# First stage of a two-layer graph attention kernel: three fp32r products of high and low parts, and edge scores computed by TensorE

### Which function is being tuned?

```python
def _L0_gnn_ref(x, edge_index, W, att_src, att_dst, bias):   # N 3125, E 50000, H 4, C 256, D_IN 1024
    xp = (x @ W).reshape(N, H, C)
    a_src = jnp.einsum('nhc,hc->nh', xp, att_src)
    a_dst = jnp.einsum('nhc,hc->nh', xp, att_dst)
    ...
    e = jax.nn.leaky_relu(a_src[src] + a_dst[dst], NEG_SLOPE)
    ... # softmax over the edges of each dst, weighted sum of xp[src], bias, relu

h = jnp.maximum(_layernorm(x, axis=-1), 0.0)
x = x + _L0_gnn_ref(h, edge_index, L0_gnn_W, L0_gnn_att_src, L0_gnn_att_dst, L0_gnn_bias)
h = jnp.maximum(_layernorm(x, axis=-1), 0.0)
x = x + _L1_gnn_ref(h, L1_gnn_W, L1_gnn_a, src, dst)
```

### Which lines change?

W0 is split into `w_high` (rounded to fp32r by ScalarE) and `w_low` (the rest, by VectorE), and so is each transposed tile. Each float32 product becomes three fp32r products. The product's PSUM tensor is single, the transposes' is double. Before the first tile, TensorE transposes W0 and multiplies it with the attention vectors, which gives a 1024x8 matrix, also kept in two parts. The scores of a tile are then 24 products with 8 columns each, and ScalarE copies them out; VectorE's eight sums per tile are gone. Some buffers share memory.

```diff
             def multiply(i, part):
                 k = i % 2
                 pe.wait_ge(hT_done, 2 * i + part + 1)
-                if i >= 2:
-                    pe.wait_ge(xp_copied, i - 1)
+                pe.wait_ge(low_done, 2 * i + part + 1)
+                if i >= 1:
+                    pe.wait_ge(xp_copied, i)
+                elif part == 0:
+                    pe.wait_ge(va0_kept, 2)
                 for c in range(part * half, (part + 1) * half):
+                    if i == 0:
+                        pe.wait_ge(w_split, c + 1)
                     for f in range(2):
-                        last = pe.matmul(mm[k][:, f * HALF:(f + 1) * HALF], hT[k][:, c, :],
-                                         w_sb[:, c, f * HALF:(f + 1) * HALF], start=c == 0, stop=c == KC - 1)
+                        cols = slice(f * HALF, (f + 1) * HALF)
+                        pe.matmul(mm[:, cols], hT_high[k][:, c, :], w_high[:, c, cols], start=c == 0, stop=False)
+                        pe.matmul(mm[:, cols], hT_high[k][:, c, :], w_low[:, c, cols], start=False, stop=False)
+                        last = pe.matmul(mm[:, cols], hT_low[k][:, c, :], w_high[:, c, cols],
+                                         start=False, stop=c == KC - 1)
...
+            def score(i):
+                k = i % 2
+                pe.wait_ge(att_kept if i == 0 else scores_kept, 1 if i == 0 else 3 * i)
+                for c in range(KC):
+                    pe.matmul(scores, hT_high[k][:, c, :], va0[:, c, 0, :], start=c == 0, stop=False)
+                    pe.matmul(scores, hT_high[k][:, c, :], va0[:, c, 1, :], start=False, stop=False)
+                    last = pe.matmul(scores, hT_low[k][:, c, :], va0[:, c, 0, :], start=False, stop=c == KC - 1)
+                last.then_inc(scored, 1)
+
+            def turn_w(c, k):
...
+                for n in range(half):
+                    b = k * half + n
+                    last = pe.transpose(tp[k][:, n * P:(n + 1) * P], w_sb[:, c, b * P:(b + 1) * P],
+                                        ident[:, :])
+                last.then_inc(wT_turned, 1)
+
+            def apply_att(c, k):
+                pe.wait_ge(wT_kept, 2 * c + k + 1)
+                by_head = va_sums.rearrange("p (k j h) -> p k h j", k=KC, j=2)
+                for n in range(half):
+                    b = k * half + n
+                    last = pe.matmul(by_head[:, c, b // 2, :], wT[k][:, n * P:(n + 1) * P], att_cols[:, :, b],
+                                     start=b % 2 == 0, stop=b % 2 == 1, skip_group_check=True)
+                last.then_inc(wT_used, 1)
...
             for i in range(TILES):
                 if i + 1 < TILES:
                     transpose_h(i + 1, 0)
...
                 multiply(i, 1)
+                score(i)
```

ScalarE:

```diff
+            def keep_turned_w(c):
+                for k in range(2):
+                    act.wait_ge(wT_turned, 2 * c + k + 1)
+                    if c >= 1:
+                        act.wait_ge(wT_used, 2 * (c - 1) + k + 1)
+                    act.activation(wT[k][:, :], tp[k][:, :], ACT.Copy).then_inc(wT_kept, 1)
+
+            def round_w(c):
+                act.wait_ge(w_in[c], 16)
...
+                act.activation(w_high[:, c, :], w_sb[:, c, :], ACT.Copy).then_inc(w_rounded, 1)
+
+            def keep_scores(i):
+                act.wait_ge(scored, i + 1)
+                act.activation(a_src[:, i, :], scores[:, 0:H], ACT.Copy).then_inc(scores_kept, 1)
+                act.activation(a_dst[:, i, :], scores[:, H:2 * H], ACT.Copy).then_inc(scores_kept, 1)
+                act.activation(row[i % 2][:, D:D + H], scores[:, 0:H], ACT.Copy).then_inc(scores_kept, 1)
...
-            statistics(1)
-            normalise(1)
+            for c in range(KC):
+                keep_turned_w(c)
+                round_w(c)
+                if c == half - 1:
+                    statistics(1)
+                    normalise(1)
+            act.wait_ge(wT_used, 2 * KC)
+            act.activation(va0[:, :, 0, :], va_sums.rearrange("p (k s) -> p k s", k=KC), ACT.Copy).then_inc(va0_kept, 1)
```

VectorE:

```diff
-            def score(i):
...
-                for h in range(H):
-                    for j in range(2):
-                        dve.tensor_tensor_reduce(out=prod[:, :], in0=row[k][:, h * C:(h + 1) * C],
-                                                 in1=att_bc[:, j, h * C:(h + 1) * C], scale=1.0, scalar=0.0,
-                                                 op0=ALU.mult, op1=ALU.add, accum_out=asd[k][:, j, h:h + 1])\
-                            .then_inc(scored, 1)
...
+            def split_h(i, k):
+                dve.wait_ge(hT_done, 2 * i + k + 1)
+                part = slice(k * half, (k + 1) * half)
+                dve.tensor_tensor(hT_low[i % 2][:, part, :].rearrange("p k n -> p (k n)"), tp[k][:, :],
+                                  hT_high[i % 2][:, part, :].bitcast(F32).rearrange("p k n -> p (k n)"),
+                                  ALU.subtract).then_inc(low_done, 1)
+
+            def split_w(c):
+                dve.wait_ge(w_rounded, c + 1)
+                dve.wait_ge(wT_turned, 2 * c + 2)
+                dve.tensor_tensor(w_low[:, c, :], w_sb[:, c, :], w_high[:, c, :].bitcast(F32),
+                                  ALU.subtract).then_inc(w_split, 1)
...
             split_edges()
+            for k in range(2):
+                split_h(0, k)
+            for c in range(half):
+                split_w(c)
             rescale(1)
             first_rows()
+            for c in range(half, KC):
+                split_w(c)
+            split_va()
             fields()
             for c in chunks_of(-1):
                 rank_chunk(c)
-            dve.wait_ge(weights_in, 16 * (KC + 2))
             for i in range(TILES):
                 for c in chunks_of(i - 3):
                     keep_run(c)
                 for c in chunks_of(i - 2):
                     spread_chunk(c)
+                if i + 1 < TILES:
+                    split_h(i + 1, 0)
                 if i + 2 < TILES:
                     rescale(i + 2)
+                if i + 1 < TILES:
+                    split_h(i + 1, 1)
...
-                score(i)
```

More of the change, by code:

```diff
@@ L189, in sem, with eb @@
             return nc.alloc_semaphore("p_" + name)
-        w_sb = sb("w0_sb", [P, KC, D])
-        att_bc = sb("att_bc", [P, 2, D])
+        with ExitStack() as early:
+            def eb(name, shape, dt=F32):
+                return early.enter_context(nc.sbuf_tensor(name, shape, dt))
+            w_sb = eb("w0_sb", [P, KC, D])
+            eb("w0_high_part", [P, KC // 2, D])
+            d_i = eb("d_i", [EQ, LEN], I32)
+            s_i = eb("s_i", [EQ, LEN], I32)
+            pack = eb("pack", [EQ, LEN], I32)
+            part_i = [eb(f"part_i{k}", [EQ, LEN], I32) for k in range(3)]
+            sw_f = eb("sw_f", [EQ, LEN])
+            pay_f = eb("pay_f", [EQ, LEN])
+        w_low = sb("w0_low", [P, KC, D], F32R)
+        w_high = sb("w0_high", [P, KC, D], F32R)
+        att_rows = sb("att_rows", [2 * KC, P])
+        att_cols = sb("att_cols", [P, 2, KC])
+        va0 = sb("w0_att", [P, KC, 2, 2 * H], F32R)
         xt = [sb(f"xt{k}", [P, D]) for k in range(2)]
         ht = [sb(f"ht{k}", [P, D]) for k in range(2)]
-        hT = [sb(f"hT{k}", [P, KC, P]) for k in range(2)]
+        hT_high = [sb(f"hT_high{k}", [P, KC, P], F32R) for k in range(2)]
+        hT_low = [sb("hT_low0", [P, KC, P], F32R)]
+        with ExitStack() as early:
+            wT = [early.enter_context(nc.sbuf_tensor(f"wT{k}", [P, HALF], F32)) for k in range(2)]
+        hT_low.append(sb("hT_low1", [P, KC, P], F32R))
         row = [sb(f"row_l0_{k}", [P, ROW0]) for k in range(2)]
@@ L203, in lists_and_project @@
         nbias = [sb(f"nbias_l0_{k}", [P, 1]) for k in range(2)]
-        prod = sb("prod", [P, C])
-        asd = [sb(f"asd{k}", [P, 2, H]) for k in range(2)]
         eps = sb("eps", [P, 1])
-        d_i = sb("d_i", [EQ, LEN], I32)
-        s_i = sb("s_i", [EQ, LEN], I32)
-        pack = sb("pack", [EQ, LEN], I32)
         tail_pack = sb("tail_pack", [TAIL_ROWS // 2, 2 * PULL], I32)
-        part_i = [sb(f"part_i{k}", [EQ, LEN], I32) for k in range(3)]
         last16 = sb("last16", [EQ, EJ, P // PULL], BF16)
         win16 = sb("win16", [EQ, LEN], BF16)
-        sw_f = sb("sw_f", [EQ, LEN])
-        pay_f = sb("pay_f", [EQ, LEN])
-        last_bc = sb("last_bc", [NWP, EPAD // PULL], BF16)
         chunk = [sb(f"chunk{k}", [NWP, CW], BF16) for k in range(AHEAD)]
@@ L231, in lists_and_project @@
         pulled = sb("pulled", [NWP, CAP], I32)
[L232 to L236, removed]
+        lines = sb("lines", [NWP, 5 * CAP])
         junk = sb("junk", [NWP, CAP], BF16)
@@ L271, in lists_and_project @@
         va = sb("va", [P, 2 * KC])
-        va_rows = sb("va_rows", [2 * KC, P])
-        tp = ctx.enter_context(nc.psum_tensor("tp", [P, HALF], F32))
         nought = ctx.enter_context(nc.psum_tensor("nought", [P, HALF], F32))
```

(103 more changed lines are left out.)

### Where does the old version spend its time?

The page is one execution under the profiler, slowest core; times in us unless marked ns, Lnnn a source line. Parts: engine busy times, 40 slices in busy tenths (PEclk is TensorE's granted clock), DMA queues, the critical chain, the costliest instruction groups (busy, mean ns, idle before and its releaser), DMA issues. The chain is left out here.

```text
span 2001.6 us, 27577 instructions
## 1 busy us (share of the span) xinstructions
PE 1569.2 (78%) x10293; PEld 821.1 (41%) x10293; DVE 1261.7 (63%) x2895; ACT 448.7 (22%) x768; POOL 1042.7 (52%) x1060
## 2 busy tenths in 40 slices
PE   4896999888157887777777787259888898998996
PEld 2453444443033444344433444015444444444454
DVE  4999999997337777777777778443444333344442
ACT  3332333221002112211222112122122122221221
POOL 1121212212647677767777761367677676676730
PEclk9897999998558777878778878569999999999998
DMA  7322323221779999999999995599999999999961
GB/s 237 92 83 70 87 87 104 87 83 59 297 289 341 364 379 377 383 366 385 376 377 380 375 371 181 200 410 376 366 360 353 362 362 359 350 366 345 356 238 48
DMA packets 170579, 554.46 MB, mean 277 GB/s; under 512 B 32196, under 2 KB 37179, under 8 KB 170081
## 3 DMA queue, kind: packets, MB, share of 16 engines
q0 software_dynamic: 128128, 417.93, 56.4%
q1 hardware_dynamic: 38708, 121.44, 17.6%
q10 hardware_dynamic: 3600, 13.24, 1.8%
HBM read 547.51 MB, written 53.52 MB: 300 GB/s over the span
## 5 line engine op out<-in xcount | busy, mean ns | idle before, releaser
L1101 POOL DMA_INDIRECT ring<-layer_rows,idx x360 | 399.6, 1110 | 195.0 <-issue 87.2
L1651 POOL DMA_INDIRECT ring<-layer_rows,idx x360 | 375.8, 1044 | 169.2 <-issue 97.3
L587 PE MATMUL mm<-w_sb,hT 128*128 128x512 f32 x800 | 361.9, 606 | 0.0
L1231 PE MATMUL acc<-ring,weight 128*32 128x256 f32 (+1 forms) x3600 | 344.9, 483 | 11.9 <-issue 5.9
L1713 PE MATMUL acc<-ring,weight 128*32 128x512 f32 x1600 | 211.2, 623 | 36.2 <-issue 34.2
L587 PEld LDWEIGHTS mm<-w_sb,hT 128*128 128x128 f32 x800 | 153.0, 197 | 174.3 <-issue 174.3
L1231 PEld LDWEIGHTS acc<-ring,weight 128*32 128x32 f32 (+1 forms) x3600 | 155.8, 138 | 147.6 <-issue 113.9
L1819 DVE TENSOR_TENSOR hT_low<-tp_l,hT_high 128x512 fp32r<-128x512 f32 x50 | 34.6, 692 | 248.3 <-issue 200.8
L466 POOL CAST row_l<-asd 128x4 bf16<-128x4 f32 x25 | 4.7, 189 | 336.2 <-DVE asd L676 336.2
L1745 PE MATMUL mm_l<-w_high,hT_high 128*128 128x512 f32 x400 | 169.5, 424 | 6.4 <-issue 4.6
L1747 PE MATMUL mm_l<-w_high,hT_low 128*128 128x512 f32 x400 | 161.9, 405 | 6.3 <-issue 5.9
(11 more groups left out here) (273 smaller groups left out, 2353.9 us busy)
## 6 DMA issues: line engine op xcount, KB each, us to landing
layer_rows<-row_l ACTq DMA_DIRECT2D x25, 517.0 KB
layer_rows<-row_l SPq DMA_DIRECT2D x25, 514.0 KB
x<-xb SPq DMA_DIRECT2D x25, 512.0 KB
x1t<-x SPq DMA_DIRECT2D x25, 512.0 KB
xt<-in_x_dram SPq DMA_DIRECT2D x24, 512.0 KB
xb<-in_x_dram SPq DMA_DIRECT2D x24, 512.0 KB
own<-layer_rows SPq DMA_DIRECT2D x24, 512.0 KB
out_dram<-y SPq DMA_DIRECT2D x24, 512.0 KB
```

Of the source, the lines that this page charges most:

```text
L587: last = pe.matmul(mm[k][:, f * HALF:(f + 1) * HALF], hT[k][:, c, :], w_sb[:, c, f * HALF:(f + 1) * HALF], start=c == 0, stop=c == KC - 1)
L1101: pool.indirect_dma_start(out=ring[:, t % 2, blocks(c), :][:, q, :], out_offset=None, in_=table0, in_offset=bass.IndirectOffsetOnAxis(ap=i ...
L1231: last = pe.matmul(acc[t % 2][k * n:(k + 1) * n, h, :], by[:, k, h, :], ring[:, t % 2, blocks(c), h * C:(h + 1) * C][:, k, :], start=c == ...
L1651: pool.indirect_dma_start(out=fetched(t, c)[:, q, :], out_offset=None, in_=table1, in_offset=bass.IndirectOffsetOnAxis(ap=idx, axis=0), bo ...
```

### How fast was the old version?

| what | before |
| --- | --- |
| median of 3 runs | 2009.69 us (2007.54 to 2012.29) |
| the profiled execution: time, span | 2002.9 us, 2001.6 us |
| first product of the first stage begins | 26.03 us |
| last product of the first stage ends | 498.3 us (484.33 + 13.96) |
| first 100 us: PE busy, DVE busy, clock | 62.22, 69.35, 0.91 |
| float32 products with W0 (L587) | x800, 361.9 us, mean 606 ns |
| score sums (L676) | x200, 84.8 us, mean 424 ns; read of the accumulator 81 ns each |
| scans of the chunks on DVE (L772) | x28, 108.8 us, mean 3887 ns |
| copy of transposes by ACT (L519), 128x512 | 593 ns |
| copy of a product by ACT (L527), 128x1024 | 1011 ns |
| subtraction that makes a low part in the third stage (L1819), 128x512 | x50, mean 692 ns |
| DVE waits for `last_bc` to land, then reads it (L705) | begins at 35.26 us, 6.75 us |

### Did it help?

New time over old: 1.0031, so close to no change.

The changed kernel took 2014.44 us in the median of 34 runs, the kernel before 2008.67 us in 34 runs beside them. The ratio is 1.0031 with a 95% interval of 1.0016 to 1.0046: the change makes the kernel slower by about 6 us. I had forecast 1996 us, and faster with a chance of 0.70.

What follows compares the result with a forecast made beforehand. PE was to become the first stage's limit: first product near 48 us, fourth tile near 100, 22 tiles of 17.2 us, ending at 486 instead of 498. Sum: 10 to 20 us less, 1996 us, range 1978 to 2016.

Steps and rivals of the forecast that it cites:

- the tile that I took as the base: First stage, kernel before: a tile read as without waits at full clock, 16.9 us on PE (297.75 to 314.63).
- VectorE is the limit before and the change relieves it: First stage: DVE, busy 95 of 100 us, sets the pace and falls from about 19 to 16.5 us a tile.
- A tiny score product costs about 0.12 us, 2.9 us a tile: First stage on PE: 24 tiny score products, each with its own load of weights, add 2.9 us a tile.
- The way I named to the slower side: A tiny product costs 0.19 us, a tile 19 us; kernel ends at 2025 us; slower by over 0.2% had chance 0.20.
- TensorE needs 17.2 us a tile at full clock, as before: First stage: fp32r products save 2.5 us, scores add 2.9 us, so PE needs about 17.2 us and becomes the limit.
- With few waits left, the clock stays near 1: First stage: PE's clock, 0.90 before, should stay near 1 with few waits for DVE left.
- The front gets 22 us longer, bound by ScalarE and by VectorE's split: Before the first tile: ACT's copies and rounding and DVE's late split of W0 move the first product from 26 to 48 us.
- The fourth tile starts near 100 us and 22 tiles of 17.2 us follow, to 486 us: First stage: three tiles wait for low parts; the rest end at 478, or 486 with dips and waits, instead of 498.
- Later stages stay as they are: Behind the first stage: the later stages keep their time, and the tail of the first stage hardly changes.

Runs made afterwards that it cites:

- ten more runs: The changed kernel as it is, run once more beside the kernel before: ratio 1.0045, median 2008.94 us against 2000.45.
- the four experiments: Changed kernel with scores spread 0.9932, short preparation 0.9977, three score products 0.9835, fp32r with scores back on VectorE 1.0149; ratios to the kernel before.
- another run: The changed kernel with three score products behind each chunk's six large products instead of 24 in one block: ratio 0.9932 to the kernel before.

### Why was the prediction wrong?

**The main cause.** The change takes work from VectorE, which was the limit of the first stage, and gives TensorE more time per tile than the cheaper products save, until TensorE is the limit itself; and it makes TensorE start 35.5 us later. Per tile without waits TensorE needed 15.66 us before and needs 17.27 us after: the three fp32r products save 2.5 us, the 24 score products cost 2.6 us, and the low clock that follows their block costs 1.5 us. The mean tile still falls from 18.9 to 18.0 us: over the 25 tiles TensorE is busy 24.3 us longer and idle 46.0 us less, as its waits for VectorE (47.1 us) are gone. That gives back 21.7 us over 25 tiles and 4.5 us in the tail, against the 35.5 us of the start. The first stage ends 9.3 us later, and the kernel takes 0.31% more time (0.16 to 0.46%; 0.45% in ten more runs).

**What failed in the forecast.** Two steps: the clock of TensorE, which was to stay near 1 and was 0.89, and the start, which was to come at 48 us and came at 61.5. Together they put the end of TensorE's work in this stage at 512.7 instead of 486 us. A third error hid a part of this: the tile that I took as the base held a stretch at the low clock itself. With the scores spread among the large products, and so with a clock of 0.98, the kernel took 1995 us, nearly the 1996 of the forecast. This does not confirm the forecast: in that run, too, the first product came 11 us later than forecast (58.93 us), and a tile took 15.68 and not 17.2 us; the two deviations nearly cancel.

Point by point:

- *VectorE is the limit before and the change relieves it.* Right. DVE's busy time fell from 95 to 84 us in the stretch from 100 to 200 us, and from 18.0 to 15.1 us a tile in the mean from 100 to 450 us (forecast: about 19 to 16.5). With fp32r products but the scores left on VectorE the kernel took 1.0149 of the time before, with 65.8 us of waits of TensorE for VectorE: fp32r without the move of the scores is a loss.

- *A tiny score product costs about 0.12 us, 2.9 us a tile.* Right: 0.112 us, 2.6 us. The way I named to the slower side, 0.19 us for each load of weights, did not come; the slower side came by another way.

- *TensorE needs 17.2 us a tile at full clock, as before.* The number was hit (17.27) by two errors that cancel. The 16.9 us I read for a tile before held transposes and products at the low clock, behind a wait for VectorE (four transposes in 1.08 us); a tile at full clock took 15.66 us, 1.2 us less. And to the new tile I gave a clock near 1, where it loses 1.5 us.

- *With few waits left, the clock stays near 1.* This is the first step that failed. TensorE was busy in all of the 100 us from 100 on, and its clock was 0.89, no better than the 0.90 of before; from 100 to 450 us it was 0.89 against 0.94. The block of 24 products with 8 columns, 2.6 us long and with the list products behind it, brings the low clock, and the following nine products start 0.43 us apart instead of 0.23. With the same products spread, three behind each chunk, a tile took 15.68 us, the clock from 100 to 450 us was 0.98 instead of 0.89, and the kernel took 0.9932 of the time before. This one placement is worth about 20 us, more than the whole loss. It is shown by a run in which the work is the same and only its order differs; some 2.6 us of its gain came with an earlier start. The Trainium skill, "TensorE: Matmul & The Clock Gate", section "The HAM clock gate", describes two clocks of 1.2 and 2.4 GHz and gives idle stretches as what brings the lower one; its spacing at the lower one, 426.7 ns for 512 columns, agrees with the trace (0.427 us), at the upper one it gives 215.7 ns and the fp32r products stand 0.233 us apart. As to the cause the measurement decides: here there was no idle time at all before the fall.

- *The front gets 22 us longer, bound by ScalarE and by VectorE's split.* The term was mis-sized: it is 35.5 us. I had counted the copies of ScalarE (2.2 us a chunk) and left the steps of TensorE out. They are 16 steps of 2.45 us and run at the low clock (four transposes in 1.09 us instead of 0.60; at the high clock a step took 1.28 us): 41.7 us in all, from 19.1 to 60.8 us. With this preparation made for one chunk of eight the first product began at 46.1 us, close to the 48 us of the forecast, and the kernel took 0.9977 of the time before, about 11 us less than the changed kernel. So 15.4 of the 35.5 us are TensorE's preparation. The other 20.1 us are a wait that the forecast names only in part: the first product waits for the low part of the 1024x8 matrix, which VectorE forms behind the last split of W0. Without the matrix the first product began at 29.56 us, though W0 was split all the same. Whether forming the matrix part earlier would help was not tried.

- *The fourth tile starts near 100 us and 22 tiles of 17.2 us follow, to 486 us.* The fourth tile started at 115 us (114.98) and the last list product ended at 512.7 us. Of the 27 us between, 15 are the later start of the fourth tile, and the rest is the pace, 18.0 us a tile against the 17.5 that I took with dips. Before, the early tiles waited 14.6 us for VectorE ahead of 60 us, so a part of the early start had been lost there.

- *Later stages stay as they are.* Right within what the runs show: the four experiments shift the start of the second stage by -35.7, -15.4, -4.3 and +26.4 us against the kernel before, and their ratios are 0.9835, 0.9932, 0.9977 and 1.0149, which is -33, -14, -5 and +30 us of 2010. For the change itself the shift is +9.3 us and the medians differ by 6 us, or by 8.5 in ten more runs. The tail at the end of the first stage became 4.5 us shorter, where I had left it as it was.

What stays open: which share of the low clock belongs to the 8-column products and which to the short list products directly behind them was not separated. With 3 score products in front of the same list products the tile had no slow stretch, so the list products alone do not bring it. Spread scores together with a short preparation were not tried.

### What carries over to other kernels?

When work moves from the engine that is the limit to its neighbour, add up the neighbour's time per unit at its real rates, with the start-up work included, before counting the relief as a gain. On TensorE, don't put many products of few columns in one block: spread them between wide ones, which in this kernel took 1.6 us off each tile with the same work. A duration that is read as "at full clock" has to be checked against the spacing of the records in it, since a stretch with a low clock inside makes the baseline too dear and hides what the change adds.

### What did the runs show of the hardware that I had not expected?

TensorE fell to the low clock while the trace shows it busy without a gap: 24 products of 128x8 in 2.6 us, and some short ones behind, are followed by nine wide products 0.43 us apart. In the preparation, with transposes and products of two columns, it stayed at the low rate for some 40 us although it was occupied nearly throughout. In another run the same preparation reached the high rate for some 3 us, from about 22.5 to 26 us, and fell back in the midst of the same gapless work. The granted clock of the preparation read 1.00 in the one and 0.50 in the other, with the same rows; the duration of a known operation (four transposes, 1.09 or 0.60 us) was the better witness. An fp32r product of 8 columns starts 0.112 us after the one before it, and one of 512 columns 0.233 us: 64 times the columns cost only twice the time, when each brings weights of its own.
